# Two graph layers on eight cores: the first weights issued right behind x, all later loads held until the row statistics

## The chip, the cores and the metric

The kernel runs on the 8 NeuronCores of one Trainium2 chip, four on each die. There are 16 graphs, and each core computes two of them on its own, without talking to the others. The metric is the device time of the slowest core, in microseconds (us). Every core has five engines that run side by side and wait for one another through semaphores: PE (TensorE, matrix products), DVE (VectorE), ACT (ScalarE), POOL (GpSimd) and SP (SyncE, which here only issues DMAs). ACT issues DMAs too. All DMAs of a core are carried by the same 16 DMA engines.

## The reference, cut to what matters

```python
h = relu(layernorm(x))                              # x: 16 graphs, 512 rows, 256 columns
q, k, v = h @ Wq.T + bq, h @ Wk.T + bk, h @ Wv.T + bv
w = adj * exp(q @ k.T)
x = x + (w / w.sum(axis=2, keepdims=True)) @ v      # layer 0
h = relu(layernorm(x))
q, k = split(h @ Wqk);  v = h @ Wv1
agg = adj @ (k * mask[:, :, None])
w = mask * sum(q * agg, axis=-1) / 16
x = x + softmax(w, axis=1)[:, :, None] * v          # layer 1
```

## The kernel before

Rows are put on the 128 partitions, so that a graph of 512 rows is four tiles (T = 4) of 128 x 256. Products that need more exactness than the fast format gives are made of a high and a low half ("h" and "l" at the end of a name: M0h and M0l, hTh and hTl). The order of the work on each engine is written out by hand, once for each engine, and each engine runs its list in that order. A wait in one list therefore holds up everything that is written behind it in that list.

The start of the program is what the change touches. PE first does 19 warm-up products on a tile of ones (line 848; the profile counts 38, as each is carried out in two passes). Then it waits for `wq_sb` (the query weight with its bias, the key bias and the node mask in columns, loaded from `wq_cols`) and for `wk_sb`, and forms the product M0 of the two weights in PSUM, `ps` (lines 857 to 862, recorded at line 671, the line of the helper `accumulate`). It transposes the normalised x of the first graph (`xn`, line 689), and ACT and DVE bring M0 and the transposed h back to SBUF as halves. With those PE projects h by M0 (`project_s`, the first instruction `ps<-hTh,M0h`), and from there goes through values, scores, weighted values and the second layer, the two graphs interleaved.

DVE takes the statistics of the first graph's x in two halves (BATCH_NORM_STATS2, line 394), tiles 2 and 3 first; each of the four instructions adds one to the semaphore `stats1`. POOL raises the variance to the power -1/2 (line 219), DVE and ACT normalise (lines 544 and 267). Later loads have their first users here: `wvT_sb` on ACT at line 334; the second graph's x (`x_in[1]`) on DVE at line 394, whose result leads over POOL (line 215) and the scaled mean `nmr` (line 421) to ACT's normalising at line 267; `wqkT_sb` on ACT at line 339, which stands ahead of that normalising; the adjacency `adjT_in[0]` on DVE at line 463; `bv_all` on POOL at line 222, whose result the residual at line 475 needs; `mask_all` and `adj_in` on POOL at line 231; `wv1_sb` on DVE at line 617.

SP issues nearly all loads, one after the other, in the order of lines 179 to 193. In that list stand two waits: one for the constants that POOL writes (`const_ready`, line 180) ahead of `wq_sb`, and one for the first half of x to have landed (line 182) ahead of the rest. ACT issues the other half of x and `wk_sb`, with the same wait for `const_ready` in between (line 324). `stored` and the six stores are at the end and are not touched.

Of the kernel before, what the change touches and what calls it, by code (L numbers as in the profile page):

```python
# [16 lines left out]
DMA = 16  # L17
# [12 lines left out]
def graph_layers_kernel(nc, x, adj, adjT, nodemask, wq_cols, wk, wvT, bv, wqkT, wv1, out):  # L30
    B, N, D = x.shape
    T = N // P
# [10 lines left out]
    adjT_rows = adjT.rearrange("b (t p) i -> b p t i", p=P)  # L43
    out_rows = out.rearrange("b (t p) d -> b p t d", p=P)
    first, second = Graph(0), Graph(1)

    with ExitStack() as ctx:
        def sb(name, shape, dt=F32):
            return ctx.enter_context(nc.sbuf_tensor(name, shape, dt))

        def sem(name):
            return ctx.enter_context(nc.semaphore(name))
# [23 lines left out]
        def score_bank(t):  # L76
            return ps[:, BANK_S[t]]
# [24 lines left out]
        adjT_in = [sb(f"adjT_in{i}", [P, T, N]) for i in range(B)]  # L102
# [26 lines left out]


        x_landed = [[sem(f"x_landed0{part}") for part in "ab"], [sem("x_landed1")]]
        adjT_landed = [sem(f"adjT_landed{i}") for i in range(B)]
        adj_landed = [sem(f"adj_landed{i}") for i in range(B)]
        mask_landed = [sem(f"mask_landed{i}") for i in range(B)]
        wq_landed, wk_landed, wqk_landed = sem("wq_landed"), sem("wk_landed"), sem("wqk_landed")
# [2 lines left out]
        ones_ready, const_ready, v_ones = sem("ones_ready"), sem("const_ready"), sem("v_ones")  # L138
# [8 lines left out]
        stats1, moments1, var1 = sem("stats1"), sem("moments1"), sem("var1")  # L147
# [23 lines left out]
        X_PARTS, HALVES, TILES1 = (slice(0, 2), slice(2, 4)), (1, 0), (2, 3, 0, 1)  # L171
# [5 lines left out]
        @block.sync  # L177
        def _(sp):
            sp.dma_start(x_in[0][:, X_PARTS[1]], x_rows[0][:, X_PARTS[1]]).then_inc(x_landed[0][1], DMA)
            sp.wait_ge(const_ready, 3)  # L180
            sp.dma_start(wq_sb[:], wq_cols).then_inc(wq_landed, DMA)
            sp.wait_ge(x_landed[0][1], DMA)
            sp.dma_start(wvT_sb[:], wvT.rearrange("(k p) d -> p k d", p=P)).then_inc(wv_landed, DMA)
            sp.dma_start(x_in[1][:], x_rows[1]).then_inc(x_landed[1][0], DMA)
            sp.dma_start(wqkT_sb[:], wqkT.rearrange("(k p) d -> p k d", p=P)).then_inc(wqk_landed, DMA)
            sp.dma_start(bv_all[:], bv.rearrange("(a d) -> a d", a=1).to_broadcast([P, D])).then_inc(bv_landed, DMA)
            sp.dma_start(adjT_in[0][:], adjT_rows[0]).then_inc(adjT_landed[0], DMA)
            for i in range(B):
                if i > 0:
                    sp.dma_start(wv1_sb[:], wv1.rearrange("(k p) d -> p k d", p=P)).then_inc(wv1_landed, DMA)  # L190
                    sp.dma_start(adjT_in[i][:], adjT_rows[i]).then_inc(adjT_landed[i], DMA)
                sp.dma_start(mask_all[i][:], nodemask[i:i + 1, :].to_broadcast([P, N])).then_inc(mask_landed[i], DMA)
                sp.dma_start(adj_in[i][:], adj_rows[i]).then_inc(adj_landed[i], DMA)


            stores = 0

            def store(n, tiles):
                sp.dma_start(out_rows[n.number, :, tiles], x1[n.number][:, tiles]).then_inc(stored, DMA)
                return stores + 1  # L200

            for tiles in slice(0, 2), slice(2, 3), slice(3, 4):
                sp.wait_ge(y_by_pool, tiles.stop)
                stores = store(first, tiles)
            for tiles in slice(0, 2), slice(2, 3), slice(3, 4):
                sp.wait_ge(y_by_dve, tiles.stop)
                stores = store(second, tiles)
            sp.wait_ge(stored, stores * DMA)
# [55 lines left out]
        def _(act):  # L264
# [56 lines left out]


            nc.scalar.dma_start(x_in[0][:, X_PARTS[0]], x_rows[0][:, X_PARTS[0]]).then_inc(x_landed[0][0], DMA)
            act.wait_ge(const_ready, 3)
            nc.scalar.dma_start(wk_sb[:], wk).then_inc(wk_landed, DMA)

            normalise1(first, TILES1[3])
# [64 lines left out]
        def _(dve):  # L392
# [66 lines left out]
            def weigh(n, t):  # L459
                dve.wait_ge(exp_ready, n.count(T, t + 1))  # L460
                if t == 0:
                    dve.wait_ge(adjT_landed[n.number], DMA)
                nc.vector.tensor_tensor(score_bank(t), score_bank(t), adjT_in[n.number][:, t], ALU.mult).then_inc(p_ready, 1)  # L463

            def P_low(n, t):
# [81 lines left out]
            for half, part in enumerate(HALVES):  # L547
                tiles = X_PARTS[part]
# [47 lines left out]
            v_low(first, 0)  # L596
            v_low(first, 1)
            weigh(first, 0)
            weigh(first, 1)
            P_low(first, 0)  # L600
            hT_low(second, 0)
            hT_low(second, 1)
            P_low(first, 1)
            weigh(first, 2)
            weigh(first, 3)
            P_low(first, 2)
# [366 lines left out]
```

## Time and profile before

| | us |
|---|---|
| median of three runs | 80.34 |
| lowest and highest run | 79.28, 81.38 |
| the profiled execution | 79.54 |
| span of its slowest core (4), first to last instruction | 77.8 |
| spans of all cores | 76.5 to 77.8 |
| PE busy on that core | 72.1 (93%) |
| DVE, ACT, POOL busy | 57.1, 32.3, 23.8 |
| DMA on that core | 8.60 MB |

The profiled execution took 1.7 us more than its longest span (79.54 against 77.8): that part lies outside the first and the last instruction. It took 0.8 us less than the median run. "Busy" says how long an engine had an instruction in work, not that this work set the end. The span counts from the first instruction, and all times in the rows below are on that clock.

### The profile page before, as it was taken

Reading aid. Unit: us, or ns where it says so; the run is one execution under the profiler, and the core shown is the slowest. Engines: PE = TensorE matmul, PEld = TensorE weight load, DVE = VectorE, ACT = ScalarE, POOL = GpSimd, SP = SyncE. Lnnn points to the kernel's source line nnn. Section 1 sums busy time; section 2 is a strip of 40 time slices with the busy share of each in tenths; the row PEclk is TensorE's granted clock in tenths of the full one; section 3 lists DMA queues with packets and bytes.
Section 4 is the critical chain, followed back from the end, with each engine's and each line's share of the span. In section 5 each row is a group of like instructions: output and inputs, shape, how many; then the busy total and the mean of one; then the engine's idle time right before and its main releaser. Section 6 shows DMA issues by size and latency. Waiting matters only on the chain.

```text
span 77.8 us, 1237 instructions; the slowest of 8 cores (76.5 to 77.8 us)
## 1 busy us (share of the span) xinstructions
PE 72.1 (93%) x440; PEld 64.5 (83%) x440; DVE 57.1 (73%) x171; ACT 32.3 (42%) x62; POOL 23.8 (31%) x27
## 2 busy tenths in 40 slices
PE   4999399999999999999999999999999999999930
PEld 4998388899787899999978879998888888899920
DVE  0098426997979964999886999498988978974540
ACT  0600338197999727200578886000055050315300
POOL 4026000013598000000579999400600000207300
PEclk9999999999999999999999999999999999999998
DMA  0899988589899995550000000000000000000673
GB/s 7 277 104 300 343 174 70 112 303 279 147 236 304 355 328 190 132 188 20 0 0 0 4 0 0 0 0 0 0 0 8 0 0 0 0 4 0 202 249 88
DMA packets 6102, 8.60 MB, mean 111 GB/s; under 512 B 336, under 2 KB 3536, under 8 KB 6096
## 3 DMA queue, kind: packets, MB, share of 16 engines
q1 hardware_dynamic: 5680, 8.00, 37.1%
q10 hardware_dynamic: 416, 0.52, 2.9%
q8 instruction: 3, 0.05, 0.3%
q14 instruction: 3, 0.02, 0.1%
HBM read 7.48 MB, written 1.05 MB: 110 GB/s over the span
## 4 chain that ended last, share of the span: by engine, by line
PE 84%; DMA 9%; POOL 1%; issue 1%; DVE 1%; POOLq 0%
PE ps L671 79%; DMA wq_sb<-wq_cols 9%; PE ps L678 3%; PE ps L689 1%; DVE x L661 1%; POOL ident L242 0%; PE ps L867 0%; POOL ones L238 0%; PE ps L843 0%; PE ps L839 0%; POOL ident L239 0%; PE ps L835 0%; POOLq L242 0%; POOL neg_half L240 0%; POOLq L967 0%
## 5 line engine op out<-in xcount | busy, mean ns | idle before, releaser
L215 POOL TENSOR_TENSOR rstd<-ve,neg_half 128x4 f32<-128x4 f32 x3 | 3.5, 1176 | 27.3 <-DVE ve L407 27.3
L231 POOL TENSOR_TENSOR adj_in<-adj_in,mask_all 128x512 f32<-128x512 f32 x8 | 10.1, 1302 | 1.0 <-DVE xn L427 1.0
L671 PE MATMUL ps<-vl,Ph 128*128 128x256 f32 x32 | 7.9, 281 | 0.0
L671 PE MATMUL ps<-vh,Ph 128*128 128x258 f32 x32 | 7.9, 282 | 0.0
L848 PE MATMUL ps<-ones 128*128 128x128 f32 x38 | 6.6, 356 | 1.0 <-POOL ones L238 1.0
L848 PEld LDWEIGHTS ps<-ones 128*128 128x128 f32 x38 | 6.4, 269 | 1.0 <-POOL ones L238 1.0
L236 POOL TENSOR_TENSOR x<-sv,x 128x256 f32<-128x256 f32 x4 | 3.0, 745 | 13.6 <-ACT sv L319 13.5
L671 PE MATMUL ps<-hTh,sTh 128*128 128x512 f32 x16 | 6.5, 404 | 0.0
L463 DVE TENSOR_TENSOR ps<-ps,adjT_in 128x512 f32<-128x512 f32 x8 | 5.4, 695 | 1.4 <-ACT ps L293 1.4
L671 PE MATMUL ps<-hTl,sTh 128*128 128x512 f32 x16 | 6.3, 396 | 0.0
L671 PEld LDWEIGHTS ps<-vh,Ph 128*128 128x128 f32 x32 | 6.1, 190 | 0.0
L671 PEld LDWEIGHTS ps<-vl,Ph 128*128 128x128 f32 x32 | 6.0, 188 | 0.0
L671 PE MATMUL ps<-hTh,sTl 128*128 128x512 f32 x16 | 6.0, 395 | 0.0
L485 DVE CUSTOM_DVE_ANT_0 w_products<-ps,adj_in,mask_scaled 128x512 f32<-128x512 f32 x8 | 5.7, 747 | 0.3 <-PE ps L671 0.2
L273 ACT ACTIVATE xn<-x,nmr,rstd 128x256 f32<-128x256 f32 x4 | 2.2, 594 | 8.7 <-DVE nmr L421 8.7
L293 ACT ACTIVATE ps<-ps,e_row 128x512 f32<-128x512 f32 x8 | 5.2, 663 | 1.1 <-PE ps L671 0.9
L467 DVE TENSOR_TENSOR Pl<-ps,Ph 128x512 fp32r<-128x512 f32 x8 | 5.4, 685 | 0.2
L222 POOL TENSOR_TENSOR x_in<-x_in,bv_all 128x1024 f32<-128x1024 f32 x2 | 4.7, 2390 | 2.2 <-DVE wqkl L595 2.2
L297 ACT ACTIVATE Ph<-ps 128x512 fp32r<-128x512 f32 x8 | 4.8, 599 | 0.8 <-DVE ps L463 0.8
L394 DVE BATCH_NORM_STATS2 st<-x_in 128x6 f32<-128x256 f32 x8 | 2.9, 416 | 3.0 <-DMA x_in<-x 3.0
L267 ACT ACTIVATE xn<-x_in,nmr,rstd 128x256 f32<-128x256 f32 x5 | 2.9, 596 | 5.1 <-DVE nmr L559 4.6
L288 ACT ACTIVATE vh<-ps 128x512 fp32r<-128x512 f32 x4 | 2.4, 592 | 6.2 <-PE ps L671 6.2
(149 smaller groups left out, 201.9 us busy)
## 6 DMA issues: line engine op xcount, KB each, us to landing
adjT_in<-adjT SPq DMA_DIRECT2D x2, 1024.0 KB, 15.6
adj_in<-adj SPq DMA_DIRECT2D x2, 1024.0 KB, 17.1
x_in<-x SPq DMA_DIRECT2D x1, 512.0 KB, 6.8
wqkT_sb<-wqkT SPq DMA_DIRECT2D x1, 512.0 KB, 8.7
mask_all<-nodemask SPq DMA_DIRECT2D x2, 256.0 KB, 16.8
out<-x SPq DMA_DIRECT2D x2, 256.0 KB, 2.7
out<-x SPq DMA_DIRECT2D x4, 128.0 KB, 2.1
wq_sb<-wq_cols SPq DMA_DIRECT2D x1, 262.0 KB, 7.2
```

The lines of the kernel that those rows point to most:

```text
L215: nc.gpsimd.tensor_tensor(rstd[:], ve[:], neg_half[:], ALU.pow).then_inc(rstd_sem, 1)
L222: nc.gpsimd.tensor_tensor(x_in[n.number][:], x_in[n.number][:], bv_all[:].rearrange("p (o d) -> p o d", o=1).to_broadcast([P, T, D]), ALU. ...
L231: nc.gpsimd.tensor_tensor(adj_t, adj_t, mask_all[n.number][:], ALU.mult).then_inc(adjm_ready, 1)
L236: nc.gpsimd.tensor_tensor(x1_t, sv[:, t], x1_t, ALU.add).then_inc(y_by_pool, 1)
L267: nc.scalar.activation(xn[:, t], x_in[n.number][:, t], ACT.Identity, bias=nmr1[:, t:t + 1], scale=rstd1[:, t:t + 1]).then_inc(xn_by_act, 1)
L293: nc.scalar.activation(score_bank(t), score_bank(t), ACT.Exp, bias=e_row[:, t:t + 1]).then_inc(exp_ready, 1)
L297: nc.scalar.activation(Ph[:, t], score_bank(t), ACT.Identity).then_inc(ph_ready, 1)
L463: nc.vector.tensor_tensor(score_bank(t), score_bank(t), adjT_in[n.number][:, t], ALU.mult).then_inc(p_ready, 1)
L467: nc.vector.tensor_tensor(Pl[:, t], score_bank(t), f32(Ph[:, t]), ALU.subtract).then_inc(pl_ready, 1)
L485: nc.vector.tensor_tensor_reduce(out=w_products[:, t], in0=ps[:, BANK_S2[n.number][t]], in1=adj_in[n.number][:, t], scale=mask_scaled[:, n ...
L671: mm = nc.tensor.matmul(out_ap, stationary, moving, start=begins and i == 0, stop=ends and i == len(pairs) - 1)
L848: nc.tensor.matmul(ps[:, BANK_WARM, 0:P], ones[:], ones[:], start=True, stop=True)
```

## The change

The wait for the constants is gone ahead of `wq_sb` on SP and ahead of `wk_sb` on ACT, so both are issued directly behind the halves of x. SP's wait for the landed half of x is replaced by a wait for `stats1` to reach 4, which is after all four row statistics of the first graph. Behind it stand, as before, wvT, the second x and wqkT. Then come the first adjacency in two DMAs of two tiles each, with a semaphore of its own for each, and behind them bv, which stood ahead of the adjacency. DVE waits for the first half of the adjacency ahead of tile 0 and for the second ahead of tile 2. Nothing that is computed changes.

```diff
--- before.py
+++ after.py
-        adjT_landed = [sem(f"adjT_landed{i}") for i in range(B)]
+        adjT_landed = [[sem(f"adjT_landed0{part}") for part in "ab"], [sem("adjT_landed1")]]
...
             sp.dma_start(x_in[0][:, X_PARTS[1]], x_rows[0][:, X_PARTS[1]]).then_inc(x_landed[0][1], DMA)
-            sp.wait_ge(const_ready, 3)
             sp.dma_start(wq_sb[:], wq_cols).then_inc(wq_landed, DMA)
-            sp.wait_ge(x_landed[0][1], DMA)
+            sp.wait_ge(stats1, T)
             sp.dma_start(wvT_sb[:], wvT.rearrange("(k p) d -> p k d", p=P)).then_inc(wv_landed, DMA)
             sp.dma_start(x_in[1][:], x_rows[1]).then_inc(x_landed[1][0], DMA)
             sp.dma_start(wqkT_sb[:], wqkT.rearrange("(k p) d -> p k d", p=P)).then_inc(wqk_landed, DMA)
+            for half, tiles in enumerate(X_PARTS):
+                sp.dma_start(adjT_in[0][:, tiles], adjT_rows[0][:, tiles]).then_inc(adjT_landed[0][half], DMA)
             sp.dma_start(bv_all[:], bv.rearrange("(a d) -> a d", a=1).to_broadcast([P, D])).then_inc(bv_landed, DMA)
-            sp.dma_start(adjT_in[0][:], adjT_rows[0]).then_inc(adjT_landed[0], DMA)
             for i in range(B):
                 if i > 0:
                     sp.dma_start(wv1_sb[:], wv1.rearrange("(k p) d -> p k d", p=P)).then_inc(wv1_landed, DMA)
-                    sp.dma_start(adjT_in[i][:], adjT_rows[i]).then_inc(adjT_landed[i], DMA)
+                    sp.dma_start(adjT_in[i][:], adjT_rows[i]).then_inc(adjT_landed[i][0], DMA)
...
             nc.scalar.dma_start(x_in[0][:, X_PARTS[0]], x_rows[0][:, X_PARTS[0]]).then_inc(x_landed[0][0], DMA)
-            act.wait_ge(const_ready, 3)
             nc.scalar.dma_start(wk_sb[:], wk).then_inc(wk_landed, DMA)
...
                 if t == 0:
-                    dve.wait_ge(adjT_landed[n.number], DMA)
+                    dve.wait_ge(adjT_landed[n.number][0], DMA)
+                if n is first and t == 2:
+                    dve.wait_ge(adjT_landed[0][1], DMA)
```

How the change moves SP's instructions, the DMA issues at the start of the program, before (-) and after (+). The square brackets name the semaphores that an instruction waits for; `x_in` of 128x2x256 is a half of the first graph's x, that of 128x4x256 the second graph's.

```order
 L179 DMA x_in<-x 128x2x256
-L181 DMA wq_sb<-wq_cols 128x524 [waits const_ready]
-L183 DMA wvT_sb<-wvT 128x2x256 [waits x_landed0b]
-L184 DMA x_in<-x 128x4x256
-L185 DMA wqkT_sb<-wqkT 128x4x256
-L186 DMA bv_all<-bv 128x256
-L187 DMA adjT_in<-adjT 128x4x512
+L180 DMA wq_sb<-wq_cols 128x524
+L182 DMA wvT_sb<-wvT 128x2x256 [waits stats1]
+L183 DMA x_in<-x 128x4x256
+L184 DMA wqkT_sb<-wqkT 128x4x256
+L186 DMA adjT_in<-adjT 128x2x512 x2
+L187 DMA bv_all<-bv 128x256
 L192 DMA mask_all<-nodemask 128x512
 L193 DMA adj_in<-adj 128x4x512
```

The list keeps its order except for bv and the adjacency; what moved is where SP stops: no more ahead of wq_sb, and ahead of wvT_sb for another semaphore.

On ACT, before, the instructions from the first DMA to the one that uses wqkT_sb:

```order
L323 DMA x_in<-x 128x2x256
L325 DMA wk_sb<-wk 128x512 [waits const_ready]
L267 ACT_TABLE_LOAD
L267 ACTIVATE xn<-x_in,nmr,rstd 128x256 [waits nmr1_ready]
L330 ACTIVATE M0h<-ps 128x256 [waits m0_psum] x2
L278 ACTIVATE hTh<-ps 128x512 [waits hT_psum] x2
L334 ACTIVATE Wvh<-wvT_sb 128x2x256 [waits wv_landed]
L282 ACTIVATE sTh<-ps,bias_cols 128x512 [waits sT_psum,bias_ready]
L282 ACTIVATE sTh<-ps,bias_cols 128x512 [waits sT_psum]
L339 ACTIVATE wqkh<-wqkT_sb 128x1024 [waits wqk_landed]
L267 ACTIVATE xn<-x_in,nmr,rstd 128x256 [waits nmr1_ready]
```

And after:

```order
L323 DMA x_in<-x 128x2x256
L324 DMA wk_sb<-wk 128x512
L267 ACT_TABLE_LOAD
L267 ACTIVATE xn<-x_in,nmr,rstd 128x256 [waits nmr1_ready]
```

Only the wait ahead of wk_sb has gone; the rest of ACT's list, its waits for wvT and wqkT included, stands where it stood.

## Rows read from the trace of the kernel before

**Rows 1.** Span and mean granted TensorE clock, cores 4 and 5.

```profile
core 4: 77.8 us, clock 0.996
core 5: 77.3 us, clock 1.000
```

**Rows 2.** Chain that ended last, core 4: start, length, what.

```profile
1.68 7.24 DMA wq_sb<-wq_cols
...
8.96 2.45 PE ps L671 x12
```

**Rows 3.** Timeline of PE, core 4: start, length, instruction, idle before.

```profile
8.96 0.61 PE L671 MATMUL ps<-wq_sb 128*128 128x1 f32 x4 [1.35 <-DMA wq_sb<-wq_cols]
...
12.96 0.47 PE L671 MATMUL ps<-hTh,M0h 128*128 128x512 f32 x1
```

**Rows 4.** Timeline of PE, core 5.

```profile
0.99 7.41 PE L848 MATMUL ps<-ones 128*128 128x128 f32 x38 [0.99 <-POOL ones L238]
8.24 0.50 PE L671 MATMUL ps<-wq_sb 128*128 128x1 f32 x4
...
12.13 0.47 PE L671 MATMUL ps<-hTh,M0h 128*128 128x512 f32 x1
```

**Rows 5.** Timeline of PE, core 3.

```profile
8.54 0.61 PE L671 MATMUL ps<-wq_sb 128*128 128x1 f32 x4 [0.20 <-DMA wq_sb<-wq_cols]
```

**Rows 6.** Timeline of PE, core 0.

```profile
7.54 0.61 PE L671 MATMUL ps<-wq_sb 128*128 128x1 f32 x4 [0.63 <-DMA wq_sb<-wq_cols]
```

**Rows 7.** Half microseconds, core 4: busy by engine (x instructions), PEclk, DMA share, GB/s.

```profile
3.00:3.50 0.50, 0.50 (x4) 0.50 (x3) 0.00 (x0) 0.36 (x1) 0.00 (x0) 1.00 1.11 369
...
4.00:4.50 0.50, 0.50 (x4) 0.50 (x4) 0.50 (x2) 0.00 (x0) 0.00 (x0) 1.00 1.20 42
```

**Rows 8.** Timeline of SP, core 4: DMA issues.

```profile
1.68 0.34 SPq L181 DMA_DIRECT2D wq_sb<-wq_cols  x1
3.92 0.38 SPq L183 DMA_DIRECT2D wvT_sb<-wvT  x1
...
4.85 0.51 SPq L185 DMA_DIRECT2D wqkT_sb<-wqkT  x1
```

**Rows 9.** DMA issues of core 4: count, KB each, median us from issue to landing.

```profile
adjT_in<-adjT SPq DMA_DIRECT2D x2, 1024.0 KB, 15.6
...
x_in<-x SPq DMA_DIRECT2D x1, 512.0 KB, 6.8
wqkT_sb<-wqkT SPq DMA_DIRECT2D x1, 512.0 KB, 8.7
...
wvT_sb<-wvT SPq DMA_DIRECT2D x1, 256.0 KB, 5.8
...
bv_all<-bv SPq DMA_DIRECT2D x1, 128.0 KB, 11.4
```

**Rows 10.** Timeline of DVE and ACT, core 4, in order of time.

```profile
5.32 0.75 DVE L394 BATCH_NORM_STATS2 st<-x_in 128x6 f32<-128x256 f32 x2
...
7.93 0.60 ACT L267 ACTIVATE xn<-x_in,nmr,rstd 128x256 f32<-128x256 f32 x1 [4.57 <-DVE nmr L559]
...
13.19 0.64 ACT L334 ACTIVATE Wvh<-wvT_sb 128x512 fp32r<-128x512 f32 x1
...
16.79 1.06 ACT L339 ACTIVATE wqkh<-wqkT_sb 128x1024 fp32r<-128x1024 f32 x1
...
18.36 0.60 ACT L267 ACTIVATE xn<-x_in,nmr,rstd 128x256 f32<-128x256 f32 x1 [0.51 <-DVE nmr L421]
```

**Rows 11.** Timeline of core 4 at the second transposes.

```profile
20.29 2.38 POOL L222 TENSOR_TENSOR x_in<-x_in,bv_all 128x1024 f32<-128x1024 f32 x1 [2.16 <-DVE wqkl L595]
...
21.46 0.77 PEld L678 LDWEIGHTS ps<-ident,xn 128*128 128x128 f32 x7 [0.20 <-ACT xn L267]
...
21.98 0.70 DVE L463 TENSOR_TENSOR ps<-ps,adjT_in 128x512 f32<-128x512 f32 x1 [0.41 <-ACT ps L293]
```

**Rows 12.** Uses of x_in on core 4: duration ns min/median/max, first and last start.

```profile
L475 DVE SCALAR_TENSOR_TENSOR x<-ps,row_inv,x_in x8: 484/484/485, 32.4 to 53.5; 128x256 f32<-128x256 f32 x8
```

## The prediction

> **What bounds the kernel now.** I read the spans of the cores first, then the chain that ended last, then PE's timeline on several cores. The slowest core is 4 with 77.8 us, and its granted clock is near 1, as on core 5 [rows 1]. Its chain begins with the load of wq_sb: issued at 1.68, landed 7.24 later, at 8.92, and PE starts the product M0 at 8.96 [rows 2]. Apart from that load the page puts 84% of the chain on PE. PE had finished its warm-up at 8.96 - 1.35 = 7.61 and stood idle for those 1.35 us [rows 3].
>
> What follows is a fixed length. On core 4 the first projection starts at 12.96, 4.00 behind the start of M0, and the span ends 77.8 - 12.96 = 64.8 later [rows 1, 3]. On core 5 these are 12.13 - 8.24 = 3.89 and 77.3 - 12.13 = 65.2 [rows 1, 4]. So each us by which M0 starts sooner on the slowest core is one us of the end, as long as nothing else comes late.
>
> The reader is to see a second bound beside the load: the warm-up itself. On core 5 M0 starts at 8.24 with no idle time in front of it, directly out of a warm-up of 7.41 us that began at 0.99 (its end, 8.40, is modelled) [rows 4]. That core gains nothing from an earlier weight. The start of M0 lies at 8.96 on core 4, 8.54 on core 3 after 0.20 of waiting, 8.24 on core 5, and 7.54 on core 0 after 0.63 of waiting [rows 3 to 6]. I looked through the other four cores too: all lie between core 0 and core 3.
>
> **The change part by part.** *The gate of wq and wk.* SP issued wq at 1.68 [rows 8], though its own issue of x was over at about 1.16; without the gate it goes out some 0.5 us sooner, and wk on ACT likewise. What this buys at landing isn't shown by any row, so I bound it. At most, the landing moves by the whole 0.5: core 4 then starts M0 at about 8.45, core 3 at 8.54 - 0.20 = 8.34, where its warm-up ends, core 5 at 8.24 still. At least, it moves by nothing: wq stands behind x, and the DMA engines are full in that time. From 3.00 to 3.50 their share is 1.11 at 369 GB/s, which is x; from 4.00 to 4.50 it is still 1.20, but with 42 GB/s only [rows 7]. So the engines are held by packets that hardly move when the weights begin, and an earlier place in the queue may only lengthen that.
>
> *The loads behind it.* wvT was issued at 3.92 in the middle of this [rows 8]; now wvT, the second x and wqkT wait for the fourth statistic, which ends at 5.32 + 0.75 = 6.07 on core 4 [rows 10], 2.15 later. This takes their traffic away from the last part of wq's and wk's way, on this core and on the seven others. Its worth lies between 0 (wq landed at 8.92, ahead of wvT at 3.92 + 5.8 = 9.72, which suggests that wvT stood behind it rather than beside it [rows 2, 8, 9]) and the whole rest down to core 4's own warm-up end at 7.61. Together with the 0.5 from above I take a gain at landing of 0.5 to 0.8 on core 4. More would not help: by 8.24 core 5 sets the end.
>
> The skill has a rule that speaks against this part. The Trainium skill, DMA: Bandwidth & Descriptors, section "Queues, rings and completion order", says that every DMA engine takes the descriptors of one issuing engine in ring order and goes round-robin between the rings of SP and ACT. By it, loads that SP issues behind wq can't get ahead of wq, and holding them back helps only wk; the gain would be what the 0.5 us of earlier issue brings, or nothing.
>
> *The sum for the profiled execution.* Slowest core after: M0 starts at the larger of about 8.4 (core 4) and 8.24 (core 5). The end of core 4 is 8.4 + 4.0 + 64.8 = 77.2, that of core 5 stays at 77.3 [rows 1, 3, 4]. So the span goes from 77.8 to 77.3, and with the 1.7 outside it the execution from 79.54 to 79.0: a gain of 0.5.
>
> *From there to the median.* The median run was 0.8 longer than the profiled one. The profile can't say by what. The weight's landing is the first candidate, since it already differs by 1.4 us between the cores of one execution (7.54 to 8.96 [rows 3, 6]); if a run is long because it came late on some core, the change takes that off as well. I give it a third of the 0.8. The forecast is 80.34 - 0.5 - 0.25 = 79.6.
>
> *What the later issue of the others costs.* I cost it at nothing, and each has a small cover only. Everything moves 0.5 sooner on PE while the loads are issued 2.15 later. If each still takes as long from issue to landing as before (a bound from above, as part of that was time spent behind wq): wvT lands at 6.07 + 5.8 = 11.9, and ACT wants it at 13.19 - 0.5 = 12.7. The second x is issued about 0.4 behind it and lands at 6.5 + 6.8 = 13.3; DVE turned to it at about 15.0, now 14.5. wqkT lands at 4.85 + 2.15 + 8.7 = 15.7, and ACT wants it at 16.79 - 0.5 = 16.3, with another 0.51 of idle time on ACT before the next instruction [rows 8 to 10]. So the cover is 0.8, 1.2 and 1.1 us. All three are covered, wvT and wqkT only just; what each costs beyond is in the rivals.
>
> *The adjacency in halves, bv behind it.* DVE reached the first tile at 21.98 after a wait for ACT, not for the load [rows 11], so no gain is to be had on this core. I found one core (2) whose DVE did wait 1.1 us for it, and its span from the first projection on is no longer than that of core 5. The first half, with 512 KB instead of 1024 KB and without bv's 128 KB ahead, should land sooner than the whole did, although it is issued later. One more DMA costs SP about 0.4 to 0.5 of issue, as its neighbours do [rows 8], and SP has nothing waiting behind but loads that are used from 37 us on. bv took 11.4 [rows 9], landed near 16.8, and POOL used it at 20.29, where it had waited for something else. The sum that POOL makes of it takes 2.38, and is first read at 32.4 [rows 11, 12], so bv may come up to about 9 us late. Both parts: 0.
>
> *x itself.* wq and wk now reach the DMA engines while x is still in transit. Normalised x is complete on ACT at 7.93 + 0.60 = 8.53, and PE comes to its transposes at 8.96 + 2.45 = 11.41 [rows 2, 10]; even with M0 0.5 sooner there are 2.4 us of cover on core 4. On core 7, where DVE got x 1.2 us later (at 5.16, not 3.92), the same subtraction leaves about 0.6. A delay of x of up to half a us costs nothing.
>
> **The rivals.** *The landing doesn't move.* The 42 GB/s with full engines [rows 7] are a limit of the memory or of the rings, and wq comes when that is over. For: the low rate begins as soon as the weights begin, ahead of the arrival of wvT, and the ring rule says the same. Against: nothing shows that the low rate would last to the same point of time. Time: 80.3.
>
> *The late core was the typical cost.* The 0.8 of the median run came all from late weights, and they now land before the warm-up ends on every core. Then 79.0 is reached in most runs, and where the clock lets the warm-up end sooner than core 5's 8.24, less: 78.4 to 79.0. For: six of eight cores waited for wq in this execution. Against: the warm-up bound hardly moves, since it stands at 8.2 to 8.3 on three cores.
>
> *wqkT comes late* (the slower side). ACT stands at line 339, with the normalising of the second x behind it, and PE's second transposes already wait for exactly that, by 0.20 [rows 11]. So from the end of the cover on every us of delay is one us of the end. It decides from a landing of wqkT at 15.7 + 1.1 = 16.8, that is from 9.8 us of transit instead of 8.7, and outweighs the gain of 0.5 from 10.3. On core 7 statistics end 1.2 us later, which takes most of the cover. For: the four large loads now start at one time on all cores. Against: wq and wk are out of the way by then, so transit should be shorter. One us too much gives 80.34 - 0.5 + 1.0 = 80.8. The same chain runs from the second x over DVE, with like cover.
>
> **How the numbers follow.** The forecast (landing 0.3 to 1.2 us sooner on the slowest core, 79.1 to 80.0) gets 0.56, the landing that doesn't move 0.22, the typical cost 0.12, the late wqkT 0.10. About 2% (1.6 us) is what a measurement of this kernel can tell from no change. Faster by more than that means below 78.7, which only part of the third case and the edge of the first give: 0.11. Slower by more than that, above 81.9, wants wqkT two us beyond its cover: 0.04. The same: 0.85. The range runs from 78.7 to 80.9; it holds the first two cases, the late wqkT up to one us, and most of the rest.
>
> **What would show it.** In the changed profile wq is issued near 1.2 and wvT near 6 to 7. Right: the chain no longer starts with a long wq, or only on one core; M0 starts at 8.2 to 8.5 on the slowest core, behind 0 to 0.3 us of idle PE; the first projection to the end is still 64.8 to 65.2; ACT's lines for wvT and wqkT show no wait for a DMA. Wrong: wq_sb still lands near 8.9 somewhere, or the part after the first projection is longer than 65.5, with ACT or DVE waiting for wvT, x or wqkT.

## The result, and the profile after

The changed kernel is slower. Its median is 80.69 us (80.21 to 81.42, 4 runs), and that of the kernel before, with one more run, is 79.81 (79.24 to 81.38, 4 runs). The ratio is 1.0148, with a 95% interval from 1.0113 to 1.0182. The forecast was 79.6 and a gain. The profiled execution took 80.52 us, against 79.54 before. Some executions of a kernel come out some per cent longer than its others; medians and ranges count them, the ratios leave them out, and the one profile below that fell on such an execution (the kernel before with both gates of the change) isn't read.

The spans and granted clocks of its cores, all at or near full clock:

```profile
core 0: 75.6 us, clock 1.000
core 1: 78.0 us, clock 1.000
core 2: 78.3 us, clock 1.000
core 3: 76.1 us, clock 1.000
core 4: 76.0 us, clock 1.000
core 5: 78.7 us, clock 0.997
core 6: 76.7 us, clock 1.000
core 7: 75.4 us, clock 1.000
```

Before, the cores lay between 76.5 and 77.8. Now four are faster than any of before (0, 3, 4, 7) and three are slower than any of before (1, 2, 5). In each pair of neighbours, 0 and 1, 2 and 3, 4 and 5, 6 and 7, one core is well ahead of the other. The kernel's time is that of the slowest, so the four gains are worth nothing.

PE's start on core 0, and then on core 5, the slowest (where the reader compares [rows 3, 4]):

```profile
6.82 0.51 PE L672 MATMUL ps<-wq_sb 128*128 128x1 f32 x4
...
10.71 0.47 PE L672 MATMUL ps<-hTh,M0h 128*128 128x512 f32 x1
```

```profile
0.99 7.13 PE L849 MATMUL ps<-ones 128*128 128x128 f32 x38 [0.99 <-POOL ones L238]
8.54 0.60 PE L672 MATMUL ps<-wq_sb 128*128 128x1 f32 x4 [0.41 <-DMA wq_sb<-wq_cols]
9.01 1.98 PE L672 MATMUL ps<-wq_sb,wk_sb 128*128 128x257 f32 x8
10.83 1.48 PE L690 MATMUL ps<-ident,xn 128*128 128x128 f32 x8
...
12.99 0.47 PE L672 MATMUL ps<-hTh,M0h 128*128 128x512 f32 x1
```

On core 0 M0 starts at 6.82 straight out of the warm-up: the earlier weights do what was hoped for there. On core 5 M0 starts at 8.54, and the transposes of x (L690) take 1.48 instead of 1.03, as they now wait for x. The reason stands in the landings of x_in (three DMAs: the two halves of the first graph and the second graph's x), on core 0 and then on core 5:

```profile
DMA to landing us min/median/max: 3.3/3.6/4.0
```

```profile
DMA to landing us min/median/max: 6.4/6.5/6.8
```

And DVE's start and SP's issues on core 5:

```profile
7.22 0.75 DVE L393 BATCH_NORM_STATS2 st<-x_in 128x6 f32<-128x256 f32 x2 [6.26 <-DMA x_in<-x]
...
8.62 0.74 DVE L393 BATCH_NORM_STATS2 st<-x_in 128x6 f32<-128x256 f32 x2
```

```profile
0.74 0.44 SPq L179 DMA_DIRECT2D x_in<-x  x1
1.23 0.45 SPq L180 DMA_DIRECT2D wq_sb<-wq_cols  x1
9.39 0.38 SPq L182 DMA_DIRECT2D wvT_sb<-wvT  x1
9.81 0.47 SPq L183 DMA_DIRECT2D x_in<-x  x1
10.32 0.50 SPq L184 DMA_DIRECT2D wqkT_sb<-wqkT  x1
```

x lands near 7.2, so the fourth statistic ends at 9.36 and wvT goes out at 9.39, where the kernel before issued it at 3.92 on its slowest core [rows 8]. What this does, in core 5's waits (engine and line, what was waited for, us in total, times, longest):

```profile
DVE st L393 <- DMA x_in<-x: 7.1, 2, 6.3
POOL x_in L222 <- DMA bv_all<-bv: 6.6, 1, 6.6
ACT wqkh L338 <- DMA wqkT_sb<-wqkT: 2.0, 1, 2.0
...
PEld ps L679 <- ACT xn L267: 0.9, 1, 0.9
ACT Wvh L333 <- DMA wvT_sb<-wvT: 0.7, 1, 0.7
...
PE ps L679 <- ACT xn L267: 0.5, 1, 0.5
```

The chain that ended last now begins with x and goes through the wait for the statistics to wqkT (start, length, what):

```profile
0.74 6.46 DMA x_in<-x
7.22 0.76 DVE st L393 x2
...
9.81 0.47 SPq L183
10.32 8.55 DMA wqkT_sb<-wqkT
18.90 1.06 ACT wqkh L338
...
22.94 1.09 PE ps L679 x8
...
76.08 0.48 DVE x L662
```

The last piece of core 5's chain before was this:

```profile
73.79 0.48 DVE x L661
```

Core 5 against itself before: M0 starts 8.54 - 8.24 = 0.30 later, and from there to the first projection it takes 4.45 instead of 3.89 (0.56 more). From the first projection to the end of that last DVE instruction it takes 76.56 - 12.99 = 63.57 instead of 74.27 - 12.13 = 62.14, so 1.43 more. The stretch behind it, to the last instruction of the core, is 2.1 instead of 3.0; why it is shorter isn't shown. Together that is the 1.4 between 77.3 and 78.7.

The 1.43 is the price of the late loads on this core. All eight cores of the kernel before take 62.1 for the same part, and so do cores 0, 3, 4 and 7 of the changed kernel. Its late cores 1, 2, 5 and 6 take 1.1, 2.0, 1.4 and 0.7 us more. Part of it is paid at the second transposes, where PE waits for ACT, by 0.48 on core 5. Another part is paid sooner, through the second graph's x: DVE takes its statistics ahead of `sTl`, which PE needs. Core 2 shows it best:

```profile
16.03 1.41 DVE L393 BATCH_NORM_STATS2 st<-x_in 128x6 f32<-128x256 f32 x4 [1.93 <-DMA x_in<-x]
...
18.91 0.47 PE L672 MATMUL ps<-hTh,sTh 128*128 128x512 f32 x1 [1.00 <-DVE sTl L442]
```

### The profile page after: what moved, and what is told of

Its sections match the earlier page's. It is cut to its first block, busy times and chain, and to the rows that moved or that the text cites. A ratio compares the mean times of both kernels' runs of the same rounds, so it can differ in the third digit from the quotient of the medians.

```text
span 78.7 us, 1239 instructions; the slowest of 8 cores (75.4 to 78.7 us)
## 1 busy us (share of the span) xinstructions
PE 73.6 (94%) x440; PEld 64.8 (82%) x440; DVE 57.1 (72%) x171; ACT 32.1 (41%) x62; POOL 23.8 (30%) x27
## 4 chain that ended last, share of the span: by engine, by line
PE 67%; DMA 19%; ACT 5%; DVE 3%; SPq 1%; issue 1%; ACTq 0%
PE ps L672 63%; DMA wqkT_sb<-wqkT 11%; DMA x_in<-x 8%; PE ps L679 4%; ACT xn L267 2%; DVE st L393 2%; ACT wqkh L338 1%; ACT vh L288 1%; DVE x L662 1%; SPq L183 1%; SPq L182 0%; DVE ve L406 0%; DVE mom L398 0%; PE ps L844 0%; PE ps L840 0%
## 5 line engine op out<-in xcount | busy, mean ns | idle before, releaser
L849 PE MATMUL ps<-ones 128*128 128x128 f32 x38 | 7.1, 375 | 1.0 <-POOL ones L238 1.0
L849 PEld LDWEIGHTS ps<-ones 128*128 128x128 f32 x38 | 6.9, 288 | 1.0 <-POOL ones L238 1.0
```

What stands on the lines that cost most here:

```text
L849: nc.tensor.matmul(ps[:, BANK_WARM, 0:P], ones[:], ones[:], start=True, stop=True)
```

## The experiments

Each ratio is to the kernel before, run on the same chip in the same set. Three chips were used, and their medians of the kernel before are 79.32 (first and second set) and 79.86 (third set), so ratios of the first two sets aren't to be ranked against those of the third in the third decimal.

**Each part by itself.** First the wait for the statistics alone.

```diff
-            sp.wait_ge(x_landed[0][1], DMA)
+            sp.wait_ge(stats1, T)
```

> Edit: the kernel before, with only SP's wait for the landed half of x replaced by the wait for stats1 = 4. wq, wk, bv and the adjacency stay as before. Theory A (x comes late on some cores because wq and wk are issued right behind it, and the statistics gate hands that lateness on to every later load): here x lands as before (the two halves 3.1 to 4.8 us from issue on all cores), wvT is issued at 6.0 to 7.4 everywhere, ACT's wait for wqkT is at most about 0.5 us, and the time is that of before within 0.5 us (ratio 0.995 to 1.006). Theory B (the gate alone is too late, x's lateness in the changed kernel's profile was chance): ACT waits 1 us or more for wqkT on some core, ratio about 1.012 to 1.015.

Measured: 1.0016 (0.9991 to 1.0040), no difference. x landed as before, the sooner half 3.0 to 4.5 us after its issue, and wvT went out at 5.96 to 7.46. Theory A's figure for ACT's wait was too low, and theory B's was met: ACT waited 1.1 us for wqkT on core 1 and 1.3 on core 3. There the part from the first projection to the last DVE instruction took 63.0 and 62.9 instead of 62.1. So the late issue alone already has a price on two of the four cores where x is late. These cores had started M0 at 7.32 and 7.23, so that their spans were still 76.4 and 77.0, and the time of the slowest core didn't move.

Then the weights ungated alone.

```diff
-            sp.wait_ge(const_ready, 3)
             sp.dma_start(wq_sb[:], wq_cols).then_inc(wq_landed, DMA)
...
-            act.wait_ge(const_ready, 3)
             nc.scalar.dma_start(wk_sb[:], wk).then_inc(wk_landed, DMA)
```

> Edit: the kernel before, with only the two waits for const_ready ahead of wq and wk taken out. The later loads wait for the landed first half of x as before. Theory A: on some of the 8 cores a half of x lands 5 us or more from its issue, wvT is issued late there (near 6 to 8), and the time is about that of before or up to 1 us slower (ratio 1.000 to 1.012). Theory B: x lands at 3.1 to 4.8 as before, M0 starts at 8.5 or sooner on every core, and the time is 0.3 to 0.8 us below before (ratio 0.990 to 0.996).

Measured: 0.9952 (0.9933 to 0.9971), a gain of half a per cent. Neither theory had it whole. x was late on cores 0, 3, 5 and 7 (4.9 to 5.1, wvT issued at 5.70 to 6.71), as theory A said; the time was what theory B said. Core 5, where x was late, with the later loads waiting for x itself:

```profile
1.23 0.45 SPq L180 DMA_DIRECT2D wq_sb<-wq_cols  x1
6.71 0.38 SPq L182 DMA_DIRECT2D wvT_sb<-wvT  x1
7.13 0.49 SPq L183 DMA_DIRECT2D x_in<-x  x1
7.66 0.51 SPq L184 DMA_DIRECT2D wqkT_sb<-wqkT  x1
```

No wait of ACT for wqkT or wvT is left there. So the lateness of x alone is affordable for the slowest core, and the late issue alone is as well. Theory A became A': only both together make the kernel slower. The traces show what the joined case lacks. With the gate of wq and wk kept (the run before this one), the four cores with late x started M0 at 7.23 to 8.09. In the changed kernel wq is late on such cores too, and three of the four start M0 at 8.00 to 8.54.

The adjacency in halves, bv behind it, and nothing else of the change:

> Edit: the kernel before, with only the first adjacency in two halves and bv behind it. Both theories: no part in the slowdown. x lands as before, bv lands later but is used with cover, ratio 0.995 to 1.003. If bv's place mattered, the residual of the first graph would wait for POOL and the part from the first projection to the end would be longer than 65.2 us.

Measured: 0.9991 (0.9972 to 1.0009). As expected, it does nothing.

**Both gates together, and the rest of the change.** The changed kernel with its wait for the statistics put back to the landed half of x:

```diff
-            sp.wait_ge(stats1, T)
+            sp.wait_ge(x_landed[0][1], DMA)
```

> Edit: the changed kernel, with its wait for stats1 put back to the wait for the landed first half of x. Theory A: x is late on some cores as in the changed kernel, but the later loads go out 1 to 2 us sooner, since they wait for one half and not for the statistics of both; ACT waits less than 1 us for wqkT; ratio to before 1.000 to 1.008, faster than the changed kernel (1.015). Theory B: 0.990 to 0.996, like the ungated weights alone.

Measured: 0.9976 (0.9958 to 0.9994), between the ranges of the two theories, with x late on cores 1, 3, 4 and 6 (5.2 to 5.8). This one line takes the slowdown away. ACT waited for no load on any core, and DVE for the second x on core 4 only, by 0.16. Core 3, with x late, is core 5 of the changed kernel without the late loads. It starts the first projection at the same time, 12.96 against 12.99, and ends 1.4 sooner, at 77.3:

```profile
core 3: 77.3 us, clock 0.995
```

```profile
12.96 0.47 PE L672 MATMUL ps<-hTh,M0h 128*128 128x512 f32 x1
```

```profile
74.61 0.48 DVE x L662
```

The changed kernel once more:

> No edit: the changed kernel again, next to the kernels of this set. Both theories: ratio 1.010 to 1.018. In each pair of neighbouring cores (0 and 1, 2 and 3, 4 and 5, 6 and 7) one core gets x at 3.3 to 4.1 us and the other at 5.0 us or later; the slowest core is one of the late ones, with ACT waiting over 1 us for wqkT.

Measured: 1.0108 (1.0068 to 1.0148), slower again. x late on cores 0, 2, 5 and 6. The slowest are two late ones, core 5 with 78.8 (ACT waited 1.8 for wqkT, DVE 2.03 for the second x) and core 2 with 78.6 (1.6 and 1.32).

The kernel before with both gates of the change, and the adjacency and bv as before:

> Edit: the kernel before, with wq and wk ungated and the later loads at the statistics; the adjacency whole and bv ahead of it, as before. Theory A' (the two gates act together: the ungated weights make x late on one core of each pair, and the statistics gate hands it on to wvT, x of the second graph and wqkT): the same slowdown without the third part, ratio 1.008 to 1.018. Rival C (the adjacency's halves and bv behind them are needed for the slowdown, by holding POOL back for bv): ratio below 1.004.

Measured: 1.0137 (1.0094 to 1.0179). The two edits give the whole slowdown without the third, and rival C falls. Which loads its cores wait for isn't shown, as its profile isn't read; here the adjacency comes whole and behind bv, so the waits need not be those of the changed kernel.

**What holds x back.** Only wk ungated:

> Edit: the kernel before, with only the wait ahead of wk on ACT taken out; wq keeps its own. Theory A' with a shared path for the pair: the late core of a pair waits for the x and the early weights of the other, so x lands there between the 4.2 to 4.8 of the kernel before and the 5.0 to 6.7 of both ungated, near 4.6 to 5.5; ratio 0.995 to 1.001. If the lateness doesn't depend on what stands behind x (rival D: it is latency of the issue), x lands as with both ungated or as before, with no value between.

Measured: 0.9993 (0.9972 to 1.0014). The sooner half of x came at 4.5 to 5.4 on the late cores (0, 3, 5, 7), within what A' had given (4.6 to 5.5) but for one. That it lies between the two isn't shown: both weights ungated gave 4.9 to 5.1 in the one profile of that kernel, inside these figures.

wvT ungated too:

> Edit: wq and wk ungated and wvT too, directly behind wq on SP; the rest waits for the first half of x as before. Theory A' with a shared path: 256 KB more ahead of the late core's x, so x lands there near 6 to 7.5 in at least three pairs, while the early core of the pair keeps 3.1 to 4.1; ratio 0.998 to 1.012, worse than with two ungated (0.995). Rival D: x no later than with two ungated (5.0 to 6.1), ratio 0.99 to 0.997.

Measured: 0.9967 (0.9949 to 0.9985), and x at 4.8 to 5.8 on the late cores, no later than with two. The shared path, as it was put, misses here, and rival D's figures fit. 256 KB more behind wq changed nothing in this one profile, which speaks against the amount queued behind x as what counts.

wq and wk issued near 4, once the first half of x has landed:

> Edit: the kernel before, with wq and wk waiting for the landed first half of x instead of the constants, so that they are issued near 4. Theory A' (x is late on one core of a pair because wq and wk are in transit by then): with the weights away, x lands at 3.0 to 4.5 us on all eight cores, without values above 4.8. wq lands near 8 to 10.5, and the time is 1 to 2.5 us above before (80.3 to 82). If x still lands at 4.2 to 4.8 on one core of each pair, that part of its lateness is the pair's two x alone.

One profiled execution: x at 3.8 to 4.2 on the late cores (1, 2, 4, 7), against 3.9 to 4.5 with the gates of before. The kernel took 82.92 us, above the 80.3 to 82 expected. M0 could start only at 11.14 on core 7, behind 3.55 us in which PE was idle. From there to the first projection it took 5.68 instead of 4.0, and from 14.5 to 15.5 the granted clock was 0.50, the lower of its two levels. So a first part of the lateness, 0.6 to 1.1 us against the neighbour, is there without any weights in transit, and the second, 1 to 2 us, comes with the weights issued 0.5 us sooner.

**Which of the later loads cost it.** The changed kernel with wvT, the second x and wqkT at the landed half of x, and the statistics' wait behind them:

```diff
-            sp.wait_ge(stats1, T)
+            sp.wait_ge(x_landed[0][1], DMA)
             sp.dma_start(wvT_sb[:], ...)
             sp.dma_start(x_in[1][:], ...)
             sp.dma_start(wqkT_sb[:], ...)
+            sp.wait_ge(stats1, T)
```

> Edit: the changed kernel, with wvT, the second x and wqkT issued at the landed first half of x as before, and the wait for the statistics behind them, ahead of the adjacency, bv and the rest. Theory A' (the lateness of these three on the cores where x is late is the cost): the slowdown is gone, ratio 0.993 to 1.000; on the late cores they are issued near 5.8 to 6.8 and ACT waits under 0.5 us for wqkT. Rival C' (the adjacency or bv at the statistics costs it): ratio 1.008 or more.

Measured: 0.9929 (0.9899 to 0.9959). x was late on cores 1, 3, 4 and 7 (5.1 to 6.5). ACT waited for neither weight, and DVE not for the second x. Rival C' falls: it is these three loads. No run parts them; the waits above name wqkT and the second x.

And the gate at two statistics instead of four:

> Edit: the changed kernel, with the wait for stats1 = 2 instead of 4, which is one half of x and 0.75 us behind its landing. Theory A': on the late cores the loads go out at 6.3 to 7.8 instead of 7.9 to 9.4, within or little beyond their cover; ratio 0.996 to 1.005, between the gate at x (0.998) and the gate at four statistics (1.011 to 1.015). If holding the loads back brought anything by itself, it would be at or below 0.995.

Measured: 0.9938 (0.9907 to 0.9969), a little better than the range given. By its own last sentence that would speak for holding the loads back; but on the same chip the kernel with the three loads at the landed x did as well, so holding these three back isn't what brought it. Both kernels hold back the adjacency and bv; whether that brings anything isn't shown. On core 3, with x late, wvT went out at 7.42, and ACT waited only for this:

```profile
ACT wqkh L338 <- DMA wqkT_sb<-wqkT: 0.4, 1, 0.4
```

The changed kernel has 7.91 to 9.39 and 1.3 to 2.0 of waiting on the late cores. The shorter wait goes with the sooner issue: 0.75 us of statistics and the wait for the second half of x are out of the gate. The issue isn't all of it, though. On core 0 wvT went out at 7.94 and ACT waited for no load, as wqkT took 6.3 us there and M0 had started only at 8.71. Five kernels with ungated weights and a sooner gate (0.9952, 0.9976, 0.9967, 0.9929, 0.9938) beat both the kernel before and the changed one. The gains are below 1%, and I can't rank them, as they ran on different chips.

## Why the prediction was wrong, point by point

- *What bounds the kernel:* right. PE's chain from the first projection on was of fixed length while no load came late (64.7 to 65.0 to the end on cores 0, 3, 4 and 7 of the changed kernel, 62.1 of it to the last DVE instruction), and the start of M0 is what a weight's landing moves.
- *The gate of wq and wk:* right for one core of each pair, with more than was forecast: M0 at 6.82, 7.13, 7.19 and 6.82 on cores 0, 3, 4 and 7. On the other nothing was gained: 8.11, 8.00, 8.54 and 7.67 on cores 1, 2, 5 and 6, where wq landed at 7.6 to 8.5, against 7.4 to 7.9 on the cores with late x before. For the slowest core the forecast was 8.4, and 8.54 was measured.
- *x itself:* this is the step that failed. I allowed x a delay of half a us and called it free. On the four late cores x took 5.0 to 6.4 us from issue, against 3.9 to 4.4 on the late cores of before, up to 2 us more. The rows had the first sign of it: on cores 0, 2, 5 and 7 of the kernel before, x was already 0.8 to 1.1 us behind its neighbour's, and I treated that as chance between cores.
- *The later issue of the others:* this is the term that I put at nothing, and it stood on the step above. "2.15 later" was worked out on core 4, with x at 3.92. Measured on the late cores: wvT issued at 7.91 to 9.39. The transit I had taken as a bound was right (wqkT 8.6 on core 5, forecast 8.7), but the statistics turned x's lateness into theirs in full. The term measured 0.7 to 2.0 us on the four late cores instead of 0. The sign that I had named for being wrong came on cores 2 and 5: the part after the first projection took 66.3 and 65.7 us, beyond 65.5, with ACT and DVE waiting for loads.
- *The late wqkT* was named as a rival, with the right place and the right chain, and got 0.10. The measured 80.69 lies next to the 80.8 that it gave. Its condition was put as longer transit; the later statistics of core 7 stood beside it as what takes most of the cover, and that was the cause. Its price, one us for each us beyond the cover, came near: wqkT landed at 18.9 on core 5, and from the ends of their waits ACT would have turned to it at 16.9, with 0.5 of slack as before, so it was 1.4 to 1.5 late, and the chain lost 1.4. The second x, which the rival named in its last sentence with like cover, was short as well: DVE waited for it by 0.51, 1.93, 0.87 and 0.55 on cores 1, 2, 5 and 6.
- *The adjacency and bv:* right, 0. POOL waited up to 6.6 us for bv, inside the 9 us of cover. DVE waited for no adjacency on any core of the changed kernel; before, only core 2 did, for 1.1.
- *The landing that doesn't move* (the rule of ring order): wrong for the early cores, whose wq came 5.2 to 5.9 us from an issue 0.5 sooner; on the late cores wq came no sooner than before. The Trainium skill, DMA: Bandwidth & Descriptors, section "Queues, rings and completion order", says that one issuing engine's descriptors are taken in ring order on each DMA engine. By that rule alone x, which stands ahead of the weights in both rings, would lose little to them; the trace disagrees, x was up to 2 us later.

What stays open is which resource the neighbours share. In all 12 profiles that are read here exactly one core of each of the four pairs had x late, in varying places, so 48 of 48 pairs. The Trainium skill, DMA: Bandwidth & Descriptors, section "Measured (HBM→SBUF, 128 partitions, SWDGE, issued from GpSimd)", states that two cores which stream from the same part of memory each get about half of its bandwidth. The pairs agree with a shared path, but an even split would not leave one core at 3.3 and the other at 6.4, and no run here gave the two cores of a pair different programs. Each core's times count from its own first instruction, so the rows don't show whether the two start together. A difference in their starts is a rival that is left open.

## What to carry to other kernels

A wait that gates loads on computed results hands every delay of its input on to all of them, so size the gate with the input's latest core, not with the slowest core's profile. Where two cores out of a pair differ at the same load in one profile, look whether they take turns before calling it chance. Two edits that each leave the time unmoved can cost together when one spends the cover that the other needs: try them apart and joined. Compare a core's stretch up to the last computing instruction too, as the part behind it varied from 2.1 to 3.1 us in these two profiles and hid 0.9 of a loss of 1.4.

## What the runs showed of the hardware that was not expected

- One core of each pair gets its first load about 1 us late (3.0 to 3.3 us against 3.9 to 4.5 in the kernel before and the two kernels that keep its gate of wq and wk), and which one changes from run to run.
- Weights issued at 1.23 instead of 1.68, behind x in the same queues, leave the early core's x at 3.0 to 3.7 and bring the late core's to 4.8 to 6.5 in the seven profiles read with two or three weights ungated. 256 KB more in the same queue added nothing in the one profile that had them (4.8 to 5.8).
